# A value projection behind the statistics, a barrier less, and a permutation product on another engine

## The chip, the cores and the metric

The kernel runs on the 8 cores of one Trainium2 chip. Each core computes two of the 16 sequences on its own; no core reads what another writes. The metric is the device time of the slowest core, in microseconds (us). Lower is better.

Each core has TensorE (PE, matrix products into PSUM), VectorE (DVE), ScalarE (ACT), GpSimd (POOL), SyncE (SP), and 16 DMA engines that they share for transfers. Every engine works through its own instructions in the order in which they were written, and waits at semaphores for the others. DMAs that are issued by GpSimd stand in GpSimd's own instruction order, between its arithmetic.

## The reference

One transformer layer over x of shape (16, 2048, 1024), float32: a gated linear attention with 16 heads, a gated feed-forward part, a layer norm, then a mixture of experts in which each group of 16 tokens picks one token for every one of 64 expert slots, and a second layer norm. Cut to what matters here:

```python
def attn(x):                       # _L0_attn_ref
    h = rmsnorm(x, g_attn)
    q = l2norm((h @ Wq).reshape(B, T, 16, 64))
    k = l2norm((h @ Wk).reshape(B, T, 16, 64))
    v = (h @ Wv).reshape(B, T, 16, 64)
    alpha = sigmoid(h @ Wg).reshape(B, T, 16, 64)
    # per step t:  S = alpha_t * S + k_t v_t^T ;  o_t = S^T q_t
    x = x + gla(alpha, k, v, q) @ Wo
    h = rmsnorm(x, g_ffn)
    return x + (silu(h @ w1) * (h @ w2)) @ w3

def moe(x):                        # _L0_ffn_ref, groups of 16 tokens
    logits = einsum('...btd,des->...btes', grouped, controller) + tie
    perm = (logits == max over the tokens of the group)
    sel = einsum('...btd,...btes->...besd', grouped, perm)
    inner = relu(einsum('...besd,desf->...besf', sel, f1) + bias)
    inter = einsum('...besf,esfd->...besd', inner, f2)
    return einsum('...besd,...btes->...btd', inter, perm)

x = layernorm(x + attn(x))
x = layernorm(x + moe(x))
```

## The kernel before

A core takes its two sequences one after the other, each in two chunks of 1024 tokens, so there are four chunks. Activations and weights are held as bf16; a weight matrix is loaded anew from float32 in HBM for each chunk, by GpSimd's DMAs, into one large buffer WA whose parts are used again by the next stage. A chunk goes through four stages.

**Stage A, attention**, in four tiles of 256 tokens (16 tiles in all). A tile is transposed (L325), normed (L338 to L360), and projected. `proj_mm` (L375) makes one 128-row piece of a projection from 8 matmuls of 128x256; a projection is 8 such pieces, written in turn to the two halves of the PSUM banks PA and PB. Q and K are copied out by ScalarE (L386), then V (L391). The statistics follow: ScalarE squares the 16 pieces of Q and K (L399), TensorE sums each with a 16-column matmul into the bank PS (L403), VectorE bounds the sums (L412), and ScalarE forms the inverse norms by a logarithm and an exponential for q and for k (L415, L419). Then comes the gate: for each of 8 pieces a projection with Wg (L375), a copy out by VectorE (L452), an exponential and a logarithm on ScalarE (L455, L459), a scan (L464) and a dozen small operations to and fro between VectorE and ScalarE; `gate_tail` multiplies Q and K with the result. After that the recurrence over 64-token steps (L551 to L637), which is the first reader of V, and the projection with Wo (L650).

**Stage B, feed-forward**, in four tiles, with w1 (L729), w2 (L743) and w3 (L758), and an addition of each piece to the chunk's activations on VectorE (L763). Then a barrier: TensorE, VectorE and ScalarE each wait for all work of the others up to there.

**Layer norm and choice**: per 512 tokens a square of all activations (L773), sums on TensorE (L778, L782), scaling (L815, L819); then the logits (L843), their maximum and the permutation matrix (L858, L867), and another barrier (`pc_`).

**Experts**, in four blocks of 16 slots. At the start of a block its weights are loaded: f1 by 8 DMAs of 256 KB (L261), f2 by one of 2 MB (L883), into one of two buffers in turn. The loads of blocks 0 and 1 wait for the barrier `pc_` alone; those of blocks 2 and 3 wait until TensorE has finished the block before. All waits stand in GpSimd's order. Then, for each 128-token step tt, VectorE forms a permutation block from two products (L894), TensorE selects with it (L905), and VectorE and ScalarE copy the result (L913, L918). The 16 experts follow (L939, L947, L963, L970). Last comes the scatter, eight steps: SyncE's DMAs bring the expert outputs of a step into a staging buffer (`emit_stage`, L988; two buffers), `scat_prep` (L1007) forms the two permutation products again, has them transposed by TensorE (L1015) and copied by VectorE (L1018), and TensorE multiplies (L1033), two halves of 512 columns into PR and PS, which VectorE adds to the accumulated output (L1039 in block 0, L1045 later). Steps 0 and 1 are prepared ahead of the loop; step tt prepares and stages step tt+2 at its end. After the four blocks come the second layer norm and the stores, and the next chunk, which begins with two DMAs of its x (L306) that wait for no barrier, and with its weights, which do.

The helper `bld.emit(engine, fn, reads, writes)` appends an operation to an engine's list ("t" TensorE, "v" VectorE, "s" ScalarE, "p" GpSimd's arithmetic, "g" GpSimd's DMAs, "y" SyncE's DMAs) with the waits that its operands ask for. "p" and "g" share one list.

Of the kernel before, what the change touches and what calls it, by code (L numbers as in the profile page):

```python
# [29 lines left out]
NKC = D // 128  # L30
# [127 lines left out]
def build_nc():  # L158
# [27 lines left out]
    YT = sbt("YT", [128, NTT * 1024], BF16)  # L186
# [42 lines left out]
    rCN = Reg()  # L229
# [56 lines left out]
    for seq in range(SPC):  # L286
        for ch in range(NCH):
# [28 lines left out]
            for ti in range(NPT):  # L316
# [54 lines left out]
                def proj_mm(wn, mc):  # L371
                    nm, pt_, c0 = accs[na[0] % 4]
                    na[0] += 1
                    sl = rPB[nm[:2]]
                    bld.emit("t", [lambda e, kc=kc, mc=mc, wn=wn, pt_=pt_, c0=c0: e.matmul(  # L375
                        pt_[:, c0:c0 + 256], wsl(wn, kc, mc * 128, 128),
                        YT[:, A_H + kc * 256:A_H + (kc + 1) * 256],
                        start=(kc == 0), stop=(kc == NKC - 1)) for kc in range(NKC)],
                        reads=[rh, reg(rWA, wn)], writes=[sl])
                    return sl, pt_, c0  # L380

                sq_toks = {}
                for wn, dst, rdst in (("Wq", A_QH, rqh), ("Wk", A_KH, rkh)):
                    for mc in range(NKC):
# [3 lines left out]
                            reads=[sl], writes=[rdst])  # L388
                for mc in range(NKC):
                    sl, pt_, c0 = proj_mm("Wv", mc)  # L390
                    bld.emit("s", lambda e, pt_=pt_, c0=c0, mc=mc: e.copy(  # L391
                        YT[:, A_VF + mc * 256:A_VF + (mc + 1) * 256], pt_[:, c0:c0 + 256]),
                        reads=[sl], writes=[rvf])
                sstat = rPB["PS"]
# [15 lines left out]
                for which, sc0, ro0 in (("q", 0, 256), ("k", 256, 768)):  # L410
# [9 lines left out]
                        RB[0:16, rb0:rb0 + 256], ROWS[0:16, ro0 + 256:ro0 + 512], AF.Exp, scale=-0.5),  # L420
                        reads=[rmx], writes=[rrb])

                gcols = []
# [345 lines left out]

            pb = bld.barrier(extra=dbg_toks)  # L770
            for lam in range(NLN):
# [103 lines left out]
            for blk in range(NEB):  # L875
# [122 lines left out]
                def scat_prep(tt2):  # L998
                    if tt2 >= NTT:
# [6 lines left out]
                    rP_ = reg(rSC, "P" if par2 == 0 else "P1")  # L1006
                    bld.emit("p", [lambda e, tt2=tt2, blk=blk, parity=parity, pdst=pdst: e.tensor_tensor(  # L1007
                        SC[:, pdst + parity * 64:pdst + parity * 64 + 64].rearrange("p (g j) -> p g j", j=8),
# [4 lines left out]
                        ALU.mult) for parity in range(2)],  # L1013
                        reads=[rpt, rCN], writes=[rP_], extra=pc_)
                    bld.emit("t", lambda e, pdst=pdst, tb2=tb2: e.transpose(  # L1015
# [147 lines left out]
```

How the kernel before makes its waits and increments, by code:

```python
    def _wait(self, eng, pe, v):  # L68
        if self.waited[eng].get(pe, 0) >= v:
            return
        self.waited[eng][pe] = v
        sem = self.sems[pe]
        self.ops[eng].append(lambda e, sem=sem, v=v: e.wait_ge(sem, v))
# [17 lines left out]
    def emit(self, eng, fns, reads=(), writes=(), extra=()):  # L91
# [10 lines left out]
        for r in reads:  # L102
            _add(need, r.wtok)
        for w in writes:
            _add(need, w.wtok)
            need.extend(w.rtoks)
        if eng == "p":
            self.waits("g", need)
            sem = self.sems["p"]
            for i, fn in enumerate(fns):
                if i == len(fns) - 1:
                    self.ops["g"].append(lambda e, fn=fn, sem=sem: fn(e).then_inc(sem, 1))
                else:
                    self.ops["g"].append(fn)
            self.cnt["p"] += 1
# [3 lines left out]
            for w in writes:  # L119
                w.wtok = tok
                w.rtoks = []
            return tok
        self.waits(eng, need)
        if eng in ("g", "y"):
            lane = self._dma_lane(eng)
            sem = self.sems[lane]
            self._wait(eng, lane, self.cnt[lane])
            for fn in fns:
                self.ops[eng].append(lambda e, fn=fn, sem=sem: fn(e).then_inc(sem, 16))
            self.cnt[lane] += 16 * len(fns)
            tok = (lane, self.cnt[lane])
        else:
# [1 line left out]
            for i, fn in enumerate(fns):  # L134
                if i == len(fns) - 1:
                    self.ops[eng].append(lambda e, fn=fn, sem=sem: fn(e).then_inc(sem, 1))
                else:
```

## Time and profile before

| | us |
|---|---|
| median of 2 runs | 6949.83 (6940.85 to 6958.8) |
| the profiled execution, its own time | 6946.03 |
| its span, first to last instruction, on the slowest core (core 6) | 6944.5 |
| spans of the eight cores | 6861.0 to 6944.5 |
| mean granted TensorE clock of the cores, as a share of full speed | 0.657 to 0.661 |

| engine, slowest core | busy us | share of the span | instructions |
|---|---|---|---|
| TensorE matmuls | 3601.4 | 52% | 23296 |
| TensorE weight loads | 2236.2 | 32% | 23312 |
| VectorE | 2577.5 | 37% | 7654 |
| ScalarE | 1280.5 | 18% | 4201 |
| GpSimd | 618.5 | 9% | 1276 |

How to read it: the span is cut from the first to the last instruction of one profiled execution, and times in rows count from its start. L375 is line 375 of the kernel. A row of a timeline gives start and duration in us, the engine, the line, the operation, the tile written and the tiles read, how many instructions were merged (x8), and in brackets how long the engine had been idle and what ended that. A granted clock of 1.00 is TensorE's upper level (2.4 GHz), 0.50 its lower one (1.2 GHz). Busy time is an average over stages with different limits; the chain of work that ended last is followed back from the last instruction through whatever released each step.

### The profile page before, as it was taken

The page shows a single profiled execution, that of the slowest core. Times are in us where ns is not written, and L with a number is a line of the kernel's source. Part 1 is how long each engine was busy: PE and PEld are TensorE (multiplying, and loading weights), DVE is VectorE, ACT ScalarE, POOL GpSimd, SP SyncE. Part 2 cuts the span into 40 slices and gives each one's busy share as a digit, 9 for nine tenths or more (in the row PEclk, how much of TensorE's full clock was granted, in tenths as well). Part 3 has the DMA queues.
Part 4 walks back from the last instruction along what each step waited for, and adds up shares of the span by engine and source line. Part 5 has one row for each costly group of instructions (what it writes and reads, how often), then busy time and mean ns, then how long its engine had stood idle before and what let it go on. Part 6 is the DMA issues. An engine that isn't in the chain of part 4 may idle for free.

```text
span 6944.5 us, 81490 instructions; the slowest of 8 cores (6861.0 to 6944.5 us)
## 1 busy us (share of the span) xinstructions
PE 3601.4 (52%) x23296; PEld 2236.2 (32%) x23312; DVE 2577.5 (37%) x7654; ACT 1280.5 (18%) x4201; POOL 618.5 (9%) x1276
## 2 busy tenths in 40 slices
PE   3554456555355445655535544665544555376553
PEld 1332245322133224532223322453222233255321
DVE  1444412344444441234444444113444344411445
ACT  2222210100222221011022222111102222211110
POOL 2000100010100010001010001000102000100010
PEclk8665589755566658875556665897555666598655
DMA  4000150134400015013340001401433000230133
GB/s 72 4 1 1 17 94 1 22 60 70 90 4 1 1 17 94 1 25 67 61 88 4 1 1 30 81 1 25 73 64 80 4 1 1 48 63 1 27 71 73
DMA packets 113416, 249.01 MB, mean 36 GB/s; under 512 B 11824, under 2 KB 11856, under 8 KB 112992
## 3 DMA queue, kind: packets, MB, share of 16 engines
q0 software_dynamic: 89952, 193.46, 16.6%
q1 hardware_dynamic: 23040, 50.34, 3.3%
q8 instruction: 211, 3.46, 0.2%
q14 instruction: 213, 1.74, 0.1%
HBM read 386.63 MB, written 16.78 MB: 58 GB/s over the span
## 4 chain that ended last, share of the span: by engine, by line
PE 39%; DVE 21%; DMA 15%; issue 12%; ACT 8%; POOL 2%; SPq 1%; DVEq 1%; another core or an unknown queue 1%; ACTq 0%; POOLq 0%
DMA SCb<-WA 6%; DMA WA<-f 4%; PE PA L375 3%; PE PB L375 3%; DVE STATE L637 2%; DMA WA<-w 2%; DVE SCb L577 2%; PE PDB L963 2%; PE PC L939 2%; PE PA L939 2%; DVE SFf L632 2%; PE PA L729 1%; PE PG L963 1%; PE PB L729 1%; PE PC L758 1%
## 5 line engine op out<-in xcount | busy, mean ns | idle before, releaser
L375 PE MATMUL PA<-YT,WA 128*128 128x256 bf16 x2048 | 348.7, 327 | 254.9 <-DVE SFf L452 103.2
L375 PE MATMUL PB<-YT,WA 128*128 128x256 bf16 x2048 | 333.5, 317 | 258.2 <-DVE SFf L452 194.5
L375 PEld LDWEIGHTS PA<-YT,WA 128*128 128x128 bf16 x2048 | 218.9, 113 | 365.5 <-issue 314.0
L375 PEld LDWEIGHTS PB<-YT,WA 128*128 128x128 bf16 x2048 | 216.7, 111 | 361.0 <-issue 311.8
L637 DVE SCALAR_TENSOR_TENSOR STATE<-STATE,SFf 64x64 bf16<-64x64 bf16 x1024 | 288.0, 281 | 63.9 <-DVE SFf L632 3.6
L441 POOL TENSOR_TENSOR YT<-YT,SCb 128x256 bf16<-128x256 bf16 x256 | 165.5, 667 | 1571.7 <-ACT SCb L516 1144.8
L748 DVE TENSOR_TENSOR YT<-YT,PDB 128x256 bf16<-128x256 bf16 x96 | 40.4, 421 | 711.0 <-PE PDB L743 711.0
L970 DVE CAST WA<-PDB 64x512 bf16<-64x512 f32 x256 | 174.9, 683 | 316.7 <-PE PDB L963 314.6
L412 DVE TENSOR_SCALAR rows<-PS 16x256 f32<-16x256 f32 x32 | 11.9, 407 | 710.0 <-PE PS L403 710.0
L1033 PE MATMUL PR<-SCb 128*128 128x512 bf16 x112 | 65.4, 584 | 327.5 <-DMA SCb<-WA 323.5
L963 PE MATMUL PDB<-WA,SCb 64*64 64x512 bf16 x256 | 160.5, 627 | 95.3 <-DMA WA<-f 85.8
L729 PE MATMUL PA<-YT,WA 128*128 128x256 bf16 x768 | 125.6, 318 | 160.6 <-DMA WA<-w 109.9
L261 POOL DMA_DIRECT2D WA<-f x128 | 68.9, 570 | 1554.6 <-DVE SCb L894 1429.3
L918 ACT CAST WA<-PB 128x512 bf16<-128x512 f32 x128 | 75.0, 586 | 706.4 <-PE PB L905 706.4
L541 POOL COPY SCb<-YT 64x256 bf16<-64x256 bf16 x256 | 101.2, 395 | 985.8 <-PE PC L614 959.7
L580 PE MATMUL PS<-YT,SCb 128*128 128x64 bf16 x256 | 54.2, 212 | 251.4 <-DVE SCb L577 251.4
L1033 PEld LDWEIGHTS PR<-SCb 128*128 128x128 bf16 x128 | 13.3, 104 | 494.8 <-issue 494.8
L970 DVE CAST WA<-PG 64x512 bf16<-64x512 f32 x256 | 172.4, 674 | 0.2
L1007 POOL TENSOR_TENSOR SCb<-SCb,kbdP 128x64 bf16<-128x64 bf16 x256 | 68.8, 290 | 1124.9 <-PE PTB L1015 800.3
L1045 DVE TENSOR_TENSOR SBs<-SBs,PR 128x512 bf16<-128x512 bf16 x96 | 66.0, 688 | 266.5 <-PE PR L1033 183.1
L580 PE MATMUL PG<-YT,SCb 128*128 128x64 bf16 x256 | 54.1, 211 | 206.4 <-DVE SCb L577 206.4
L963 PE MATMUL PG<-WA,SCb 64*64 64x512 bf16 x256 | 160.6, 627 | 0.0
(237 smaller groups left out, 8371.1 us busy)
## 6 DMA issues: line engine op xcount, KB each, us to landing
WA<-w POOLq DMA_DIRECT2D x64, 684.0 KB, 37.2
WA<-f POOLq DMA_DIRECT2D x128, 256.0 KB, 8.5
WA<-f POOLq DMA_DIRECT2D x16, 2048.0 KB, 21.0
SCb<-WA SPq DMA_DIRECT2D x256, 128.0 KB
WA<-w POOLq DMA_DIRECT2D x84, 256.0 KB, 52.0
XS<-x POOLq DMA_DIRECT2D x32, 512.0 KB, 8.8
y<-SFf SPq DMA_DIRECT2D x32, 512.0 KB
WA<-Wq POOLq DMA_DIRECT2D x32, 256.0 KB, 11.4
```

The costliest lines, as they stand in the source:

```text
L375: bld.emit("t", [lambda e, kc=kc, mc=mc, wn=wn, pt_=pt_, c0=c0: e.matmul(pt_[:, c0:c0 + 256], wsl(wn, kc, mc * 128, 128), YT[:, A_H + kc * ...
L441: bld.emit("p", lambda e, mc=mc, dst=dst, toff=toff: e.tensor_tensor(YT[:, dst + mc * 256:dst + (mc + 1) * 256], YT[:, dst + mc * 256:dst ...
L541: bld.emit("p", [lambda e, hp=hp, hh=hh: e.tensor_copy(SC[p64(hh), S_KBD:S_KBD + 512].rearrange("p (c n) -> p c n", n=128)[:, :, hh * 64:( ...
L577: bld.emit("v", lambda e, g=g: e.tensor_tensor(SC[:, g["vbd"]:g["vbd"] + 128], g["scb"][:, 256:384], CN["bdm"][:, :], ALU.mult), reads=[sl ...
L580: bld.emit("t", lambda e, hp=hp, cc=cc, g=g: e.matmul(g["scb"][:, 0:C], SC[:, S_KBD + cc * 128:S_KBD + (cc + 1) * 128], YT[:, A_QH + hp * ...
L632: bld.emit("v", lambda e, base=base, cc=cc, g=g, puc0=puc0: e.tensor_scalar(SF[:, F_PUT:F_PUT + 64], g["pub"][:, puc0:puc0 + 64], SF[:, ba ...
L637: e.scalar_tensor_tensor(STT_[p64(hh), hp * 128 + hh * 64:hp * 128 + (hh + 1) * 64], STT_[p64(hh), hp * 128 + hh * 64:hp * 128 + (hh + 1) ...
L729: bld.emit("t", [lambda e, kc=kc, mc=mc, pt_=pt_, c0=c0, rows=rows: e.matmul(pt_[0:rows, c0:c0 + 256], wsl("w1", kc, mc * 128, rows), YT[: ...
L939: bld.emit("t", [lambda e, kc=kc, j=j, buf=buf, parity=parity, jj=jj, pbase=pbase, pcb=pcb: e.matmul(pcb[pbase:pbase + ESZ, (j % 4) * 128: ...
L963: bld.emit("t", lambda e, j=j, buf=buf, parity=parity, jj=jj, half=half, pt_=pt_, pbase=pbase: e.matmul(pt_[0:64, 0:512], SC[pbase:pbase + ...
L970: tk = bld.emit("v", lambda e, parity=parity, jj=jj, half=half, pt_=pt_: e.tensor_copy(WA[p64(parity), OFF["inter"] + jj * 1024 + half * 5 ...
L1033: bld.emit("t", lambda e, half=half, pt_=pt_, stoff=stoff, tdst=tdst: e.matmul(pt_[:, 0:512], SC[:, tdst:tdst + 128], SC[:, stoff + half * ...
```

## The change

Three edits.

1. The eight pieces of the V projection and their copies on ScalarE are written after the statistics and the inverse norms of Q and K, ahead of the gate. Before, they stood between K's projection and the statistics. The same instructions, in another order.
2. The barrier between stage B and the layer norm is dropped; the operations there keep the waits that their operands ask for.
3. The two permutation products of `scat_prep` are made by VectorE instead of GpSimd. Their explicit wait for the barrier `pc_` goes with that.

```diff
-                for mc in range(NKC):
-                    sl, pt_, c0 = proj_mm("Wv", mc)
-                    bld.emit("s", lambda e, pt_=pt_, c0=c0, mc=mc: e.copy(
-                        YT[:, A_VF + mc * 256:A_VF + (mc + 1) * 256], pt_[:, c0:c0 + 256]),
-                        reads=[sl], writes=[rvf])
                 sstat = rPB["PS"]
...
                         RB[0:16, rb0:rb0 + 256], ROWS[0:16, ro0 + 256:ro0 + 512], AF.Exp, scale=-0.5),
                         reads=[rmx], writes=[rrb])
+
+                for mc in range(NKC):
+                    sl, pt_, c0 = proj_mm("Wv", mc)
+                    bld.emit("s", lambda e, pt_=pt_, c0=c0, mc=mc: e.copy(
+                        YT[:, A_VF + mc * 256:A_VF + (mc + 1) * 256], pt_[:, c0:c0 + 256]),
+                        reads=[sl], writes=[rvf])
...
-            pb = bld.barrier(extra=dbg_toks)
+            pb = list(dbg_toks)
             for lam in range(NLN):
...
-                    bld.emit("p", [lambda e, tt2=tt2, blk=blk, parity=parity, pdst=pdst: e.tensor_tensor(
+                    bld.emit("v", [lambda e, tt2=tt2, blk=blk, parity=parity, pdst=pdst: e.tensor_tensor(
...
-                        reads=[rpt, rCN], writes=[rP_], extra=pc_)
+                        reads=[rpt, rCN], writes=[rP_])
```

(`dbg_toks` is empty in these runs.)

## Rows read from the trace of the kernel before

**Rows 1.** The page: the chain that ended last, share of the span by engine

```profile
PE 39%; DVE 21%; DMA 15%; issue 12%; ACT 8%; POOL 2%; SPq 1%; DVEq 1%; another core or an unknown queue 1%; ACTq 0%; POOLq 0%
```

**Rows 2.** Timeline of GpSimd, expert stage of the first chunk

```profile
1362.67 4.27 POOL L261 DMA_DIRECT2D WA<-f  x8 [357.26 <-DVE SCb L894]
...
1442.98 0.54 POOL L1007 TENSOR_TENSOR SCb<-SCb,kbdP 128x64 bf16<-128x64 bf16 x2 [1.93 <-PE PG L1015]
...
1444.29 3.71 POOL L261 DMA_DIRECT2D WA<-f  x7 [0.17 <-issue]
...
1725.26 1.49 POOL L306 DMA_DIRECT2D XS<-x  x2
```

**Rows 3.** Windows: length, busy by engine (instructions), PEclk, DMA share, GB/s

```profile
1393.00:1424.00 31.00, 30.43 (x145) 15.76 (x145) 19.82 (x31) 4.33 (x14) 0.00 (x0) 0.50 0.00 1
1440.00:1466.50 26.50, 5.68 (x15) 1.49 (x13) 8.60 (x17) 0.00 (x0) 6.28 (x13) 0.50 0.91 157
```

**Rows 4.** Scatter matmuls, line 1033, five blocks: ns min/median/max, first and last start

```profile
L1033 PE MATMUL PS<-SCb x8: 631/631/634, 1431.8 to 1464.8; 128*128 128x512 bf16 x8
...
L1033 PE MATMUL PS<-SCb x8: 631/631/634, 1523.7 to 1549.2; 128*128 128x512 bf16 x8
...
L1033 PE MATMUL PS<-SCb x8: 631/631/634, 1713.5 to 1743.6; 128*128 128x512 bf16 x8
...
L1033 PE MATMUL PS<-SCb x8: 631/631/634, 6597.0 to 6629.8; 128*128 128x512 bf16 x8
...
L1033 PE MATMUL PS<-SCb x8: 631/634/634, 6868.3 to 6893.5; 128*128 128x512 bf16 x8
```

**Rows 5.** The chain that ended last, in order of time: start, us, what

```profile
1366.87 26.06 DMA WA<-f
...
1425.59 5.67 DMA SCb<-WA
...
5239.57 12.91 DMA WA<-Wq
```

**Rows 6.** Timelines of VectorE and TensorE: selection (1466), and one scatter step

```profile
1466.49 0.35 DVE L894 TENSOR_TENSOR SCb<-SCb,kbdP 128x64 bf16<-128x64 bf16 x2
...
1532.31 0.69 DVE L1045 TENSOR_TENSOR SBs<-SBs,PS 128x512 bf16<-128x512 bf16 x1
...
1533.67 0.58 PE L1033 MATMUL PR<-SCb 128*128 128x512 bf16 x1 [1.72 <-DMA SCb<-WA]
```

**Rows 7.** Groups by line: busy us, mean ns | idle time before them

```profile
L773 DVE TENSOR_TENSOR SCb<-SBs 128x4096 bf16<-128x4096 bf16 x8 | 18.3, 2292 | 0.8
```

**Rows 8.** Windows of TensorE, second tile: length, busy (instructions), PEclk, DMA

```profile
298.10:308.48 10.38, 7.78 (x66) 1.00 0.00 0
...
312.25:317.18 4.93, 3.53 (x11) 0.53 0.02 3
```

**Rows 9.** Timeline of TensorE, projections Q and K of the second tile

```profile
274.99 1.87 PE L375 MATMUL PA<-YT,WA 128*128 128x256 bf16 x8 [4.11 <-DVE YT L360]
...
287.82 1.04 PE L375 MATMUL PA<-YT,WA 128*128 128x256 bf16 x8
...
297.23 1.03 PE L375 MATMUL PB<-YT,WA 128*128 128x256 bf16 x8 [0.66 <-ACT YT L386]
```

**Rows 10.** Timeline of ScalarE, second tile: last inverse norm, first gate exponential

```profile
319.18 0.41 ACT L419 ACTIVATE rowsb<-rows 16x256 bf16<-16x256 f32 x1
319.69 0.42 ACT L455 ACTIVATE SFf<-SFf 128x256 f32<-128x256 f32 x1
```

**Rows 11.** Timelines of TensorE and ScalarE, first tile of first and last chunk

```profile
94.08 1.03 PE L375 MATMUL PB<-YT,WA 128*128 128x256 bf16 x8 [0.66 <-ACT YT L386]
...
122.96 0.42 ACT L455 ACTIVATE SFf<-SFf 128x256 f32<-128x256 f32 x1 [0.64 <-DVE SFf L452]
...
5274.70 1.03 PE L375 MATMUL PB<-YT,WA 128*128 128x256 bf16 x8 [0.66 <-ACT YT L386]
...
5298.16 0.42 ACT L455 ACTIVATE SFf<-SFf 128x256 f32<-128x256 f32 x1 [0.64 <-DVE SFf L452]
```

## The prediction

> **What bounds the kernel now.** I read the core view first: the eight cores end within 1.2% of each other at the same granted clock, so the slowest core stands for all. Then the chain of work that ended last [rows 1]: no engine owns it. TensorE has 39%, VectorE 21%, DMA 15%. An edit is therefore worth what it does in its own stage, and I went through the stages that the diff touches: GpSimd's timeline, the DMA share by window, the scatter matmuls, and the projections of stage A.
>
> In the expert stage the reader should see an order of work and what it costs. GpSimd issues block 0's nine loads from 1362.67 us, but block 1's, which depend on nothing newer, only at 1443.5 to 1448.9, because the permutation products (L1007) stand ahead of them and are paced by the scatter; the last runs at 1442.98 [rows 2]. In between, the DMA engines stand at a share of 0.00 for 31 us, and then at 0.91 while block 1's load runs beside the staging copies of block 0's scatter [rows 3]. That scatter pays: its eight steps last 33.0 us from first to last (1431.8 to 1464.8), block 1's 25.5. Block 3 shows the same with the next chunk's two x loads, which GpSimd reaches at 1725.26 [rows 2]: 30.1 us. In the last chunk no x load follows, and block 3 takes 25.2 [rows 4]. The nine quiet blocks lie between 25.1 and 25.5 us, mean 25.35.
>
> **The change, part by part.**
>
> *Products from GpSimd to VectorE: what GpSimd gains.* It no longer stops for the products, so block 1's loads go out right behind block 0's, and the x loads right behind block 3's. Block 0's last load lands 26.06 us after its issue at 1366.87, at 1392.9 [rows 5]; block 1's equal bytes, at that pace, land some 26 to 30 us later, at 1419 to 1423, inside the idle window and before the staging, whose first copy starts at 1425.59 [rows 5]. So block 0 falls to the quiet length: 33.0, 32.4, 32.4 and 32.8 in the four chunks (first and last in [rows 4]) less 25.35 each is 29.2 us. Block 3 falls in three chunks, from 30.1, 32.0 and 30.2 (first in [rows 4]): 16.2 us. Together **-45.4**. Blocks 2 and 3 gain nothing at their start: their loads wait for TensorE's last matmul of the block before, which is not changed. Bounds: all of it, or nothing.
>
> *What VectorE pays.* The same pair of products is already there in the selection stage: 0.35 us [rows 6]. In the scatter, the products for step tt+2 now stand behind step tt's two additions, and behind them stand the transpose on TensorE and, in TensorE's order, the matmuls of step tt+1. For an even tt that is tight: the second addition starts at 1532.31, the products follow 0.6 us later as at 1466.49 and end at about 1533.3, and the next matmul starts at 1533.67 now [rows 6]. The transpose has 0.4 us to start and stream, and I take 0.05 us lost per such step: three in each of 16 blocks, 48 steps, **+2.4**. From below 0; from above the transpose's whole 0.4 us in series, +19. After an odd tt the next matmul comes over 4 us later, which covers it. Block start: the first two products now follow the last expert copy on VectorE, under the first staging copy's 5.67 us [rows 5]; nothing is late unless that copy takes under 2.5 us.
>
> *The dropped barrier.* VectorE, TensorE and ScalarE no longer wait at the layer norm. The last addition of stage B already waits for TensorE's last matmul, and the first norm operations read that addition's output. The eight big squares (four follow the barrier) found 0.8 us of idle time ahead of them in all [rows 7]. **0**, at most -0.8.
>
> *The value projection, moved behind the statistics.* Now the order is Q, K, V, squares with their matmuls, then the gate. TensorE runs V at 2.4 GHz (granted 1.00), and during the sparse statistics matmuls, for which ScalarE's squares set the pace, the grant falls to 0.53 [rows 8]. The gate's projection then starts at 1.2 GHz, but only its first tile is on the chain, since VectorE and ScalarE pace the rest. After the change V meets the low clock. In the second tile: K's last projection ends at 298.26 (297.23 + 1.03). The statistics take 8.70 us from the end of a projection to the start of the next (308.48 to 317.18, the edges in [rows 8]), so V starts at 306.96. Eight projections that begin at the low clock take 12.83 us (274.99 to 287.82, the first at 1.87, the last at 1.04) [rows 9]; other tiles gave 12.9 to 13.4, and I take 13.1. V's copies also queue behind four logarithms and exponentials on ScalarE, which end 2.4 us after the statistics [rows 10] where V's first copy would be ready at 2.0: +0.4. The gate then starts at 320.5 at the high clock, 1.04 + 0.10 to its VectorE copy, 0.42 + 0.10 for that, and the first gate exponential runs at 322.1 where it now runs at 319.69 [rows 10]: +2.4. Twelve such tiles: +28.9.
>
> The first tile of a chunk differs, because V's weights are late there and the statistics now fill that wait. First chunk: K ends at 95.11, +8.70 + 13.1 + 0.4 + 1.65 = 118.96 against 122.96 now, -4.0. Last chunk, where V did not wait: K ends at 5275.73, 5299.6 against 5298.16, +1.4 [rows 11]. The two between come to -1.9 and -1.7. All four: -6.2. So V is **+22.7**. Bounds: if V kept the high clock, each of 16 tiles is 2.7 us better (13.1 less the 10.38 it takes now, [rows 8]), -21; if V never left the low clock, eight at 1.87 us and their waits are some 17 us, +85. I stay near the row that is the same work after a slow stretch.
>
> A rule of the Trainium skill, page "TensorE: Matmul & The Clock Gate", section "HAM oscillation — how this bites in real kernels", ties the fall of the clock to unbroken idle gaps of TensorE. In the statistics TensorE has no long gap, it is busy 3.53 of the 4.93 us in which the grant falls [rows 8], so row and rule part; by the rule V would stay at the high clock and the sum would be 6886 us, that of the first rival below.
>
> **The sum.** -45.4 + 2.4 + 0 + 22.7 = -20.3 us. Against the profiled execution's 6946.0 this gives 6925.7. The median of the runs shown lies 3.8 higher, so I forecast **6929 us**, 0.3% less. A measurement of this kernel can tell about 2% (139 us) from no change.
>
> **Rivals.**
> *The clock stays up in V.* The V term is -21 in place of +22.7: 6929 - 43 = **6886**. For it: the statistics would now be followed by dense work at once. Against: the gate's first projection, right behind the same statistics, now runs at the low clock, and Q starts there too, at 1.87 us [rows 9].
>
> *The staging does not get faster*, because the copies are bound by something other than the loads, or the early loads run late into the scatter: 6929 + 45 = **6974**. For it: block 1's load would end only 2 to 6 us before the staging. Against: the nine quiet blocks agree within 0.4 us, and the last chunk's block 3 has everything but the x loads.
>
> *Slower: the two blocks' loads share the queue from the start.* If block 1's bytes take turns with block 0's rather than follow them, block 0's last load lands up to 25 us later in each of four chunks, and TensorE waits there already: 6929 + 100 = **7029**. It decides as soon as block 0's loads lose more than 5 us each. For it: both are nine transfers spread over 16 engines. Against: four more matrices were issued behind the last chunk's Wq, and its 4 MB still landed 12.91 us after their last issue [rows 5]. The Trainium skill ("DMA: Bandwidth & Descriptors", section "Two DMAs through the same engine are not ordered") says that within a queue of one engine descriptors start in order, but nothing orders transfers across the engines; the first half goes with that row, the second leaves this rival open.
>
> *The products cost a full turn.* Every step of the 96 loses 0.6 us, as the pair, the semaphore and the transpose in series: +58, **6985**. Against: staging, not VectorE, is what the scatter waits for.
>
> **How the numbers follow.** Chances: forecast 0.64 (own range 6905 to 6955, from +-10 us in V, +-6 in the staging and 10 from run to run); clock up 0.11; staging no faster 0.09; shared queue 0.07; products in series 0.04; others 0.05. Eight in ten lie between **6890 and 6980**: the lower end reaches most of the way to 6886, the upper end past 6974, and it leaves out the shared queue and half of the clock's case. None of the cases reaches 2%: faster 0.03, same 0.93, slower 0.04.
>
> **What would show it.** Right: block 1's loads are issued at about 5 us behind block 0's; scatter spans of 25 to 26 us in all 16 blocks; the V projection's first three tiles at 1.87 us and the first gate exponential some 2.4 us later per tile, except in first tiles. Wrong: f2 of block 0 landing well past 26 us after issue; odd scatter steps that wait for the transpose; V at 1.04 us from its first tile on. Longer waits for the loads of blocks 2 and 3, should the cores' loads meet differently, would upset the sum without touching a step.

## The result, and the profile after

The changed kernel takes **6923.58 us** (median, 6909.04 to 6945.06) beside 6954.27 us for the kernel before, timed in the same series; the ratio is **0.9944, interval 0.9932 to 0.9956**. It is 0.6% less time, inside the 2% that were called "same", and 5.4 us from the forecast of 6929. The profiled execution took 6911.38 us. How much of this was understood, and how much was luck, is the matter of the rest: the sum of the prediction was -20.3 us, and the two profiled executions lie 34.6 us apart.

The core view of the changed kernel (span, granted TensorE clock), slowest and fastest core:

```profile
core 4: 6909.8 us, clock 0.664
...
core 6: 6837.9 us, clock 0.666
```

and the page's shares of the chain that ended last, which answer to [rows 1]:

```profile
PE 40%; DVE 22%; DMA 13%; issue 12%; ACT 9%; POOL 2%; DVEq 1%; SPq 1%; ACTq 0%; another core or an unknown queue 0%; POOLq 0%
```

DMA's share fell from 15% to 13%, TensorE's and VectorE's rose by 1% each. That is where to look first: something that waited for transfers no longer does. GpSimd's timeline in the first expert stage of the changed kernel shows it, beside [rows 2]:

```profile
1364.18 4.28 POOL L261 DMA_DIRECT2D WA<-f  x8 [357.19 <-DVE SCb L895]
1368.40 0.96 POOL L884 DMA_DIRECT2D WA<-f  x1
1369.28 4.33 POOL L261 DMA_DIRECT2D WA<-f  x8
...
1646.34 1.45 POOL L306 DMA_DIRECT2D XS<-x  x2
```

Block 1's f1 loads are issued 5.10 us behind block 0's (1364.18 to 1369.28), where 81 us lay between them before, and the two x loads go out at 1646.34, right behind block 3's weights, not at 1725.26 in the middle of its scatter. The windows of the changed kernel (length, busy by engine, PEclk, DMA share, GB/s), beside [rows 3], show the same bytes in another place:

```profile
1373.50:1424.00 50.50, 31.03 (x171) 17.91 (x172) 19.35 (x34) 6.41 (x19) 1.00 (x2) 0.50 0.95 150
1436.00:1462.00 26.00, 9.30 (x22) 2.09 (x20) 12.78 (x33) 0.00 (x0) 0.00 (x0) 0.50 0.37 66
```

The stretch in which the experts compute, where the DMA engines stood idle from 1393 on, now carries the rest of block 0's load, until 1397.39, and then block 1's 4 MB (share 0.95 over both), and the scatter of block 0 has them nearly to itself (0.37 where it was 0.91). So the scatter matmuls, line 1034 here, blocks 0 and 3 of the first chunk (columns as in [rows 4]):

```profile
L1034 PE MATMUL PS<-SCb x8: 631/631/634, 1436.2 to 1461.5; 128*128 128x512 bf16 x8
...
L1034 PE MATMUL PS<-SCb x8: 631/632/634, 1707.3 to 1732.7; 128*128 128x512 bf16 x8
```

25.3 and 25.4 us from first to last start, where it was 33.0 and 30.1. What the early loads cost block 0's own load is seen from the chain that ended last:

```profile
1368.40 28.99 DMA WA<-f
...
1430.06 5.63 DMA SCb<-WA
```

Block 0's last load lands 28.99 us after its issue where it took 26.06 [rows 5], although as many bytes again were issued right behind it. But these rows are of two cores, 4 and 6, and in the kernel before the same landing took 21.4 to 26.2 us from core to core. The mean of the eight cores in this chunk rose from 23.9 to 25.2 us, over all four chunks from 20.7 to 21.1. Block 1's last load lands 46.7 us after its issue, at some 1420 us, inside the predicted 1419 to 1423 and ahead of the first staging copy at 1430.06.

The other part of the change, second tile of stage A, is in the timelines of TensorE (first three and a later line, then the gate) and ScalarE, beside [rows 9, 10]:

```profile
304.18 1.89 PE L375 MATMUL PA<-YT,WA 128*128 128x256 bf16 x8
307.00 1.87 PE L375 MATMUL PA<-YT,WA 128*128 128x256 bf16 x8 [0.93 <-ACT YT L420]
308.66 1.86 PE L375 MATMUL PB<-YT,WA 128*128 128x256 bf16 x8
311.18 1.03 PE L375 MATMUL PB<-YT,WA 128*128 128x256 bf16 x8 [0.66 <-ACT YT L420]
...
317.19 1.04 PE L375 MATMUL PA<-YT,WA 128*128 128x256 bf16 x8
```

```profile
306.19 0.41 ACT L414 ACTIVATE rowsb<-rows 16x256 bf16<-16x256 f32 x1
306.51 0.34 ACT L420 CAST YT<-PA 128x256 bf16<-128x256 f32 x1
...
318.86 0.42 ACT L456 ACTIVATE SFf<-SFf 128x256 f32<-128x256 f32 x1 [0.70 <-DVE SFf L453]
```

and in the windows of TensorE there (length, busy, PEclk, DMA), beside [rows 8]:

```profile
296.00:304.10 8.10, 4.77 (x16) 0.75 0.00 0
304.10:311.10 7.00, 5.49 (x25) 0.55 0.00 0
311.10:317.20 6.10, 4.69 (x41) 1.00 0.01 3
```

V runs its first three pieces at 1.2 GHz (1.86 to 1.89 us) and the rest at 2.4 (1.03), its first copy waits behind the last exponential (306.19), and the gate meets the high clock. These are the steps the prediction laid down.

**Where the time went, stage by stage.** For each core I cut the span of the profiled execution at fixed instructions and took the mean over the eight cores, all four chunks summed: stage A from a chunk's first normed activations to those of stage B (L358 to L700 of the kernel before), stage B from there (L702) to the first square of the layer norm (L773). This is steadier than the slowest core alone. The columns are the kernels that follow below; "path" is the mean from the first Q projection to the first gate exponential, in tiles 1 to 3 of a chunk / in the first tiles. "Core mean" is the mean span of the eight cores over all runs of a kernel, with a standard error of 1.3 to 4.5 us; "before" has one for each of the three series in which the experiments ran. The products alone, run once more, have no row: in that profiled execution four cores were granted a clock of 0.646, below all others here, so that only its scatter and its core mean are used, which stands in experiment 1.

| kernel | ratio to before (interval) | stage A, us | path, us | stage B, us | scatter block 0 | scatter block 3 | core mean, us |
|---|---|---|---|---|---|---|---|
| before | 1 | 3165.0 | 45.03 / 47.97 | 1709.8 | 130.3 | 116.7 | 6922.2, 6925.1, 6919.4 |
| after | 0.9944 (0.9932 to 0.9956) | 3180.6 | 46.86 / 46.24 | 1702.6 | 101.9 | 101.5 | 6887.0 |
| after, once more | 0.9957 (0.9941 to 0.9974) | 3180.6 | 46.90 / 46.15 | 1707.7 | 101.9 | 101.3 | 6889.9 |
| products alone | 0.9960 (0.9945 to 0.9975) | 3174.4 | 45.23 / 48.02 | 1715.0 | 101.9 | 101.5 | 6884.9 |
| V alone | 1.0007 (0.9998 to 1.0015) | 3179.1 | 46.87 / 46.42 | 1712.2 | 131.0 | 115.5 | 6931.1 |
| V alone, once more | 1.0010 (0.9997 to 1.0024) | 3176.8 | 46.81 / 46.43 | 1718.0 | 130.0 | 116.7 | 6931.9 |
| barrier alone | 1.0011 (0.9999 to 1.0024) | 3171.8 | 45.17 / 48.56 | 1711.1 | 131.4 | 116.1 | 6928.7 |
| V put back | 0.9929 (0.9917 to 0.9942) | 3171.3 | 45.20 / 47.96 | 1709.6 | 102.2 | 101.4 | 6874.0 |
| V put back, once more | 0.9930 (0.9907 to 0.9953) | 3170.3 | 45.24 / 47.27 | 1701.9 | 102.2 | 101.5 | 6876.5 |
| loads ahead, products on GpSimd | 0.9951 (0.9930 to 0.9973) | 3169.4 | 45.20 / 48.16 | 1712.5 | 103.4 | 101.4 | 6883.8 |
| after, TensorE kept busy | 0.9951 (0.9936 to 0.9966) | 3178.3 | 45.95 / 47.91 | 1716.4 | 102.4 | 101.5 | 6888.3 |
| V between the statistics | 0.9820 (0.9806 to 0.9834) | 3087.0 | 40.37 / 42.11 | 1714.3 | 103.3 | 101.4 | 6800.5 |
| the same, four banks | 0.9571 (0.9544 to 0.9597) | 2904.0 | 30.60 / 38.40 | 1719.3 | 102.2 | 101.3 | 6613.6 |

### The profile page after: what moved, and what is told of

It reads as the page before. It is cut to its first block, busy times and chain, and to the rows that moved or that the text cites. A ratio compares the mean times of both kernels' runs of the same rounds, so it can differ in the third digit from the quotient of the medians.

```text
span 6909.8 us, 81025 instructions; the slowest of 8 cores (6837.9 to 6909.8 us)
## 1 busy us (share of the span) xinstructions
PE 3603.2 (52%) x23312; PEld 2226.4 (32%) x23312; DVE 2622.5 (38%) x7910; ACT 1280.8 (19%) x4201; POOL 551.0 (8%) x1020
## 4 chain that ended last, share of the span: by engine, by line
PE 40%; DVE 22%; DMA 13%; issue 12%; ACT 9%; POOL 2%; DVEq 1%; SPq 1%; ACTq 0%; another core or an unknown queue 0%; POOLq 0%
DMA SCb<-WA 5%; DMA WA<-f 4%; PE PA L375 3%; PE PB L375 3%; DVE STATE L638 2%; DVE SCb L578 2%; DMA WA<-w 2%; PE PDB L964 2%; PE PC L940 2%; PE PA L940 2%; DVE SFf L633 2%; PE PA L730 2%; PE PG L964 1%; PE PC L759 1%; PE PB L730 1%
## 5 line engine op out<-in xcount | busy, mean ns | idle before, releaser
L730 PE MATMUL PA<-YT,WA 128*128 128x256 bf16 x768 | 120.7, 309 | 157.6 <-DMA WA<-w 106.8
L940 PE MATMUL PC<-WA 128*64 128x64 bf16 x1024 | 139.2, 291 | 30.7 <-issue 10.5
L612 PE MATMUL PA<-SCb 128*128 128x64 bf16 x256 | 57.2, 223 | 186.6 <-DVE STATE L638 186.6
```

What stands on the lines that cost most here:

```text
L730: bld.emit("t", [lambda e, kc=kc, mc=mc, pt_=pt_, c0=c0, rows=rows: e.matmul(pt_[0:rows, c0:c0 + 256], wsl("w1", kc, mc * 128, rows), YT[: ...
L940: bld.emit("t", [lambda e, kc=kc, j=j, buf=buf, parity=parity, jj=jj, pbase=pbase, pcb=pcb: e.matmul(pcb[pbase:pbase + ESZ, (j % 4) * 128: ...
```

## The experiments

**1. The products alone.** The kernel before, with the third part of the change only:

```diff
-                    bld.emit("p", [lambda e, tt2=tt2, blk=blk, parity=parity, pdst=pdst: e.tensor_tensor(
+                    bld.emit("v", [lambda e, tt2=tt2, blk=blk, parity=parity, pdst=pdst: e.tensor_tensor(
...
-                        reads=[rpt, rCN], writes=[rP_], extra=pc_)
+                        reads=[rpt, rCN], writes=[rP_])
```

> The kernel before with the products alone moved from GpSimd to VectorE; the order of V and the barrier are as before. Theory: all of the gain comes from this part, because the loads of blocks 1 and of the next chunk are no longer queued behind products that wait for staged data. Blocks 0 and 3 then scatter at 25.2 to 25.6 us per token tile like blocks 1 and 2, the two stages lose 43 us in sum, ratio to the kernel before 0.9938 (6911 us beside 6954). Rival A: the gain of 38.7 us (ratio 0.9944) holds a part of some 11 us that came from elsewhere (barrier or V order); then this kernel still gives the 43 us, and what the other kernels give differs. Rival B: products are on the path of the odd scatter steps at a full turn of VectorE; then the stages lose less than 25 us, ratio above 0.9964.

Measured 0.9960 (0.9945 to 0.9975), 28 us less. The stages did what was expected: scatter of block 0 from 130.3 to 101.9, of block 3 from 116.7 to 101.5 us, together 43.6 less, to within 0.1 of what the whole change does there. Rival B is out. But the whole run gained less than the stages, 38 us at most by the interval: the slowest core of this execution (core 4) spent 1735.8 us in stage B where the eight cores' mean was 1715.0. The core mean fell by 37 us (6922.2 to 6884.9). It was run again:

> The kernel with the products alone moved, once more. The first time it stood at 0.9960 (0.9945 to 0.9975), less than the 43 us that its own scatter stages lost, and the kernel with products and barrier stood at 0.9929. Theory: the barrier does nothing, the difference lies in the first tile of the second stage, whose weight loads differ from execution to execution by core (1694 to 1736 us for the four second stages of one core), and the slowest core sets the time; then it comes out between 0.993 and 0.996 with scatter stages at 101.5 to 102 us per block again. Rival: the barrier has a price of 20 us once the products are moved; then 0.996 again or above.

Measured 0.9948 (0.9930 to 0.9967), 36 us less; scatter of the two blocks at 102.0 and 101.4 us. The core mean fell by 40 us (6925.1 to 6884.9). The ratio lies inside the range of the theory, but its interval does not exclude a price of the barrier of some 10 to 15 us once the products are moved (experiment 4).

**2. V alone.** The kernel before, with the loop over Wv moved behind the statistics as in the change.

> The kernel before with the V projection alone moved behind the statistics; products on GpSimd and barrier as before. Theory by the stages of the two profiles: the twelve tiles 1 to 3 take 1.8 us more each from the first Q product to the first gate exponential, the four first tiles less, in sum 16 us more, ratio 1.0023 (6970 us). The sum of the prediction would give 22.7 us more, ratio 1.0033 (6977 us). Rival: what stage B and block 2 showed less (some 11 us) belongs to this edit, because a projection that ends later starts the later loads at other times; then the whole is 5 us more, ratio 1.0007 (6959 us), and the stages of B are the shorter ones in this profile too.

> The kernel before with V alone moved, once more. Theory: 14 us over the kernel before, ratio 1.0020; the first time it was 1.0007 (0.9998 to 1.0015). Rival: 1.0005 and below again, that is, over a whole run the move costs less than its stage shows, because the other cores and the weight loads take some of it back.

Measured 1.0007 (0.9998 to 1.0015) and 1.0010 (0.9997 to 1.0024), 5 to 7 us more, with intervals that reach from nothing to 17. The path is 46.87 and 46.81 us in tiles 1 to 3 against 45.03 before: the loss per tile that the change shows, to 0.06 us. The expectation's rival, that stage B is the shorter one for it, falls: stage B took 1712.2 and 1718.0 us. So the move costs time, as forecast in sign, but not the 22.7 us. The core mean shows the price more clearly than the slowest core does: it rose by 9 and by 12.5 us (6922.2 to 6931.1, 6919.4 to 6931.9), each with a standard error of some 2.

**3. The barrier alone.**

```diff
-            pb = bld.barrier(extra=dbg_toks)
+            pb = list(dbg_toks)
```

> The kernel before with the barrier ahead of the layer norm alone taken away. Theory: no wait ends on it, 0 us, ratio 1.0000. Rival: the 11 us that the changed kernel saved beside the scatter (7 in the second stage, 3 in the wait for block 2) come from here, since the weight loads of the experts no longer wait for all engines; ratio 0.9984 (6943 us), with the wait at the selection of block 2 shorter by about 1 us in each of four chunks.

Measured 1.0011 (0.9999 to 1.0024): no gain (the core mean is 6.5 us higher, with a standard error of 3), and the stage around the layer norm takes 276.6 us where it took 276.0. From block 2's first selection to its first matmul with f2, a stretch that ends on the block's loads, it takes 101.8 us in sum where it took 101.0, so the rival falls as well.

**4. The changed kernel with V put back.** Products and barrier as changed, order Q, K, V, statistics as before.

> The changed kernel with the V projection put back between Q/K and the statistics; barrier and products as changed. Theory: the V move is a loss of 16 us, so this is faster than the changed kernel by 16 us, ratio to the kernel before 0.9921 (6899 us). By the prediction's term of 22.7 us it would be 0.9911 (6892 us). Rival: the V move is paid back in the second stage (5 us net or nothing), so this stands at 0.9937 to 0.9944, level with the changed kernel.

> The changed kernel once more, on the same chip as the three below, so that the price of V's place can be read over whole runs. Theory: 0.9944 to 0.9960, with the scatter stages at 101.5 to 102 us per block and 46.9 us in the tiles 1 to 3 from the first Q product to the first gate exponential; what its first profile saved beside the scatter (7 us in the second stage, 3 us in the wait for block 2) is not there again, since these waits belong to the execution and not to the edit. Rival: they belong to the edit, and the second stage stands at 1703 us and block 2's wait at 97.6 us again.

> The changed kernel with V put back between Q/K and the statistics, once more. Theory: V behind the statistics costs 1.7 us in each of twelve tiles and gives back 6.5 us in the four first ones, 14 us net, so this stands 14 us under the changed kernel of the same call (0.0020 of the ratio). Rival: the V move is worth nothing over a whole run, level within 0.0010.

Measured 0.9929 (0.9917 to 0.9942) and, beside the changed kernel on the same chip, 0.9930 (0.9907 to 0.9953) against 0.9957 (0.9941 to 0.9974). V's place costs the changed kernel 0.0015 and 0.0027 of the ratio, 10 and 19 us; the intervals of a pair overlap, the sign is the same both times. On the core mean it is 13 us both times (6887.0 against 6874.0, 6889.9 against 6876.5), with standard errors of 3 and 5. The changed kernel, run once more, had the same paths and scatters, stage B at 1707.7 and block 2's stretch at 98.9 us, between its first values (1702.6 and 97.6) and those of before (1709.8 and 101.0), which decides for neither reading of these two.

Three kernels with the products' gain keep the barrier (0.9960, 0.9948, 0.9951), two with V early drop it (0.9929, 0.9930): 16 us apart on the mean of the ratios and 9 us apart on the core means (6883.8 to 6884.9 against 6874.0 and 6876.5), while dropping the barrier alone brought nothing. No stage of the profiles shows this difference; the waits for loads differ by as much from one execution to the next. It stays open.

**5. Loads ahead, products still on GpSimd.** Is it the engine or the queue? The kernel before, with block 1's loads and the next chunk's first x loads written ahead of the products:

```diff
-            for blk in range(NEB):
+            def blk_load(blk):
...
+            for blk in range(NEB):
...
+                if blk == 0:
+                    blk_load(0)
+                    blk_load(1)
+                elif blk >= 2:
+                    blk_load(blk)
+                if blk == NEB - 1 and (seq, ch) != (SPC - 1, NCH - 1):
...
+                    emit_xload(0, sq2, ch2 * TC)
+                    emit_xload(1, sq2, ch2 * TC)
...
```

> The kernel before with the products left on GpSimd, and the loads that stood behind them emitted ahead instead: block 1's right behind block 0's, the next chunk's first two x tiles right behind block 3's loads. Theory: what cost the scatter its 45 us was the place of those DMA issues in GpSimd's queue (it issues them late, beside the staging), not the engine that makes the products. Then blocks 0 and 3 scatter at 25.2 to 25.6 us per token tile here too, the two stages lose 43 us, level with the kernel that moves the products alone (ratio 0.9940 to 0.9960). Rival: the products themselves are slow on GpSimd beside VectorE's work; then the scatter of blocks 0 and 3 stays at 29 us and more, ratio 1.000.

GpSimd's timeline of this kernel (L1025 are the products):

```profile
1363.87 4.27 POOL L261 DMA_DIRECT2D WA<-f  x8 [353.42 <-DVE SCb L912]
1368.07 0.97 POOL L885 DMA_DIRECT2D WA<-f  x1
1368.95 4.32 POOL L261 DMA_DIRECT2D WA<-f  x8
...
1435.87 0.54 POOL L1025 TENSOR_TENSOR SCb<-SCb,kbdP 128x64 bf16<-128x64 bf16 x2 [7.00 <-PE PTB L1033]
1438.62 0.54 POOL L1025 TENSOR_TENSOR SCb<-SCb,kbdP 128x64 bf16<-128x64 bf16 x2 [2.21 <-PE PG L1033]
```

and its scatter matmuls, blocks 0 and 3 of the first chunk:

```profile
L1051 PE MATMUL PS<-SCb x8: 631/634/634, 1434.6 to 1460.0; 128*128 128x512 bf16 x8
...
L1051 PE MATMUL PS<-SCb x8: 631/634/634, 1711.6 to 1736.9; 128*128 128x512 bf16 x8
```

The products still run on GpSimd, paced by the scatter as before, and the scatter takes 25.4 and 25.3 us. Ratio 0.9951 (0.9930 to 0.9973), level with the products alone, and so is the core mean. The gain was not the faster engine, which is worth 1.5 us of the 43.6 at most (block 0 at 103.4 against 101.9): it was a DMA issue that stood behind waiting arithmetic in the same queue.

**6. TensorE kept busy through the statistics.** The changed kernel, with two matmuls more behind each statistics matmul, into a bank whose contents nobody reads then; the output does not depend on them.

```diff
+                        bld.emit("t", [lambda e, mc=mc, kd=kd: e.matmul(
+                            PC[:, 0:256], wsl("Wv", kd, mc * 128, 128),
+                            YT[:, A_H + kd * 256:A_H + (kd + 1) * 256],
+                            start=True, stop=True) for kd in range(2)],
+                            reads=[rh, reg(rWA, "Wv")], writes=[rPB["PC"]])
```

> The changed kernel, with two more matmuls of 256 columns after each statistics matmul, into a bank that nothing reads then: only TensorE's activity in the statistics changes, nothing is computed from them. Theory: the V pieces behind the statistics take 1.88 us in place of 1.04 because the granted clock has fallen there; with TensorE kept busy the clock stays at full, four pieces save 0.8 us each at most, and from the first Q product to the first gate exponential a tile takes 45.0 us in place of 46.86, 30 us less over 16 tiles, ratio to the kernel before 0.990. Rival A: ScalarE's copies behind its logarithms and exponentials set the pace of V, not the clock; then 46.9 us stays, ratio 0.9944. Rival B: the extra matmuls themselves lengthen the statistics (7.46 us now) by more than V gains; ratio above 0.9950.

The windows of TensorE's stage here, on core 4 (length, busy of PE, PEld, DVE, ACT, POOL, then PEclk, DMA share, GB/s): the statistics, then V. And the first V pieces on TensorE:

```profile
298.60:307.60 9.00, 8.42 (x49) 3.31 (x50) 0.08 (x1) 6.57 (x17) 0.00 (x0) 1.00 0.01 2
307.60:319.70 12.10, 8.56 (x74) 6.64 (x71) 0.66 (x2) 4.41 (x12) 0.00 (x0) 1.00 0.00 0
```

```profile
307.57 1.04 PE L375 MATMUL PA<-YT,WA 128*128 128x256 bf16 x8
310.16 1.03 PE L375 MATMUL PA<-YT,WA 128*128 128x256 bf16 x8 [1.55 <-ACT YT L425]
311.03 1.04 PE L375 MATMUL PB<-YT,WA 128*128 128x256 bf16 x8
```

The grant stays at 1.00 and V's pieces take 1.04 us from the first on. So the clock part of the V term is real. It is not all of it: with the fast pieces, TensorE waits 1.55 us for the first copy, which stands behind the logarithms and exponentials on ScalarE. From the end of the statistics to the first gate exponential it takes 13.30 us in place of 14.82; the statistics themselves grew from 7.46 to 8.03, and the path fell by 0.9 us, half of what I expected. The first tiles lose it again, 47.91 against 46.24 us, and the view of TensorE's waits in the first tile of core 4 says why (us in total, times, longest):

```profile
PE PC L404 <- DMA WA<-Wv: 2.1, 1, 2.1
```

The added matmuls read Wv, so the wait for Wv that the changed kernel hides under the statistics is back. That shows the prediction's first-tile term from the other side. In all 0.9951 (0.9936 to 0.9966): no gain over the changed kernel.

**7. V between the statistics.** If TensorE is idle in the statistics and the clock falls because of it, V belongs there. One V piece behind every second statistics matmul, copied by VectorE:

```diff
+                        if mc % 2 == 1:
+                            vm = (0 if wn == "Wq" else 4) + mc // 2
+                            sl, pt_, c0 = proj_mm("Wv", vm)
+                            bld.emit("v", lambda e, pt_=pt_, c0=c0, vm=vm: e.tensor_copy(
+                                YT[:, A_VF + vm * 256:A_VF + (vm + 1) * 256], pt_[:, c0:c0 + 256]),
+                                reads=[sl], writes=[rvf])
...
```

The loop over Wv behind the statistics is gone.

> The changed kernel with V neither ahead of the statistics nor behind them but between: one V piece after every second statistics matmul, its copy out of PSUM by VectorE, which has nothing to do there. Theory: TensorE is idle for most of the statistics' 7.46 us, so V (8 pieces of 1.04 us at full clock) lies there; statistics and V together take about 10.5 us, and a tile takes 24.6 + 10.5 + 2.9 = 38.0 us from the first Q product to the first gate exponential in place of 46.86: 142 us less over 16 tiles, ratio to the kernel before 0.974 (6781 us). Rival: the clock stays low in the mixed stretch and the pieces take 1.88 us; then 17.5 us for the stretch, 45.0 us per tile, 30 us less, ratio 0.990.

The window of the statistics with V in them, and three lines of TensorE in it, on core 4:

```profile
295.80:307.50 11.70, 9.76 (x72) 5.78 (x72) 2.96 (x7) 5.29 (x15) 0.00 (x0) 1.00 0.01 1
```

```profile
296.38 1.05 PE L375 MATMUL PA<-YT,WA 128*128 128x256 bf16 x8
297.36 0.39 PE L398 MATMUL PS<-SCb,khsel 128*16 128x256 bf16 x2
298.22 1.03 PE L375 MATMUL PA<-YT,WA 128*128 128x256 bf16 x8 [0.47 <-DVE YT L407]
```

Granted 1.00 throughout, pieces at 1.03 to 1.05 us, V all but hidden: ratio **0.9820** (0.9806 to 0.9834), 125 us less than before and 89 less than the changed kernel. The path is 40.37 us where I had expected 38.0. The stretch takes 11.3 us and not 10.5, as every second piece waits half a microsecond for the copy of the piece before it, whose result lies in the other half of the same bank; and behind it come 4.5 us and not 2.9, as the last piece's copy stands on VectorE ahead of the bound on the sums. The edit also takes V's copies from ScalarE to VectorE; what that is worth by itself was not tested.

**8. Four banks.** The last wait, tested by itself: each piece in a bank of its own, four in turn. The four banks also serve the projection with Wo, which takes its places from the same list.

```diff
-                accs = [("PA0", PA, 0), ("PA1", PA, 256), ("PB0", PB, 0), ("PB1", PB, 256)]
+                accs = [("PA0", PA, 0), ("PB0", PB, 0), ("PC0", PC, 0), ("PD0", PD, 0)]
```

> The kernel with V between the statistics, and besides each projection piece in a PSUM bank of its own, four in turn, in place of two halves of two banks. Theory: what paces the pieces at full clock is that a piece waits for the copy of its bank's other half (0.66 us on every second piece, behind 1.03 and 1.04 us); with four banks that wait goes, Q and K save some 5 us per tile and V and the gate some 1 to 2 us, 16 tiles save 80 to 110 us, ratio to the kernel before 0.966 to 0.971. Rival: ScalarE's copies, at 0.87 us apart, or the clock set the pace; then 0.982 stays.

TensorE in the Q projection and in the mixed stretch:

```profile
266.33 1.04 PE L375 MATMUL PA<-YT,WA 128*128 128x256 bf16 x8
267.20 1.04 PE L375 MATMUL PB<-YT,WA 128*128 128x256 bf16 x8
...
278.46 1.05 PE L375 MATMUL PA<-YT,WA 128*128 128x256 bf16 x8
279.44 0.38 PE L398 MATMUL PS<-SCb,khsel 128*16 128x256 bf16 x2
```

Pieces now follow each other at 0.87 us (266.33 to 267.20) with no idle time named ahead of them, so that a pair takes 1.74 us where it took 2.57 before. From Q to the statistics it takes 17.2 us in place of 24.5, the statistics with V 9.5 in place of 11.3, and the whole kernel **0.9571** (0.9544 to 0.9597): 6654.44 us, the best of this study. My 80 to 110 us were too few; it saved 173 more than experiment 7. I had counted one wait of 0.66 us on every second piece at full clock; Q and K became 7.3 us per tile shorter and not 5, and the projection with Wo, which I had left out, gave 3.3 us per tile more (12.5 to 9.2). The Trainium skill, page "PSUM — Partial Sum Buffer", section "PSUM bank collisions raise a hardware error", says to guard PSUM by bank and not by address. The kernel before does that, and the rows agree with what follows from it: a half bank is no second buffer.

## Why the prediction was right, and where it was not

**Products: right in mechanism and size.** Block 0's scatter lost 28.4 us (predicted 29.2), block 3's 15.2 (16.2). Experiments 1 and 5 show that it is this and nothing else, and that the cause is the order in GpSimd's queue. VectorE's price, taken at +2.4 us, was nothing: blocks 1 and 2, which have no gain to hide it, scatter at 101.6 and 101.4 us where they took 101.6 and 101.5. The timeline of step 1 in the changed kernel's first block shows how close it is, and step 3 is like it:

```profile
1437.92 0.35 DVE L1008 TENSOR_TENSOR SCb<-SCb,kbdP 128x64 bf16<-128x64 bf16 x2
1438.53 0.27 PE L1016 MATMUL PTB<-kident,SCb 128*128 128x128 bf16 x1 [1.69 <-DVE SCb L1008]
1438.84 0.58 PE L1034 MATMUL PR<-SCb 128*128 128x512 bf16 x1
...
1445.94 0.26 PE L1016 MATMUL PTB<-kident,SCb 128*128 128x128 bf16 x1 [1.58 <-DVE SCb L1008]
1446.17 0.59 PE L1034 MATMUL PR<-SCb 128*128 128x512 bf16 x1
```

The odd steps 1, 3 and 5 do start right behind the transpose, which the prediction had named as a sign of being wrong. But the staging would have released them at nearly the same time: from the second half of step 0 to the first of step 1 it takes 2.63 us here (1436.21 to 1438.84) and took 2.46 in the quiet block 1 before (1523.68 to 1526.14), and between steps 2 and 3 it is 2.44 against 2.47 (1443.73 to 1446.17, 1531.20 to 1533.67). The even steps wait for staging as before, and over the eight nothing is lost.

**The shared queue: rightly left as a rival.** It needed block 0's loads to lose 5 us each. On the mean of eight cores and four chunks the last one lands 20.5 to 21.1 us after its issue in the four kernels without early loads and 21.1 to 21.9 us in the ten with them, in the means 20.8 and 21.6; the wait for block 0's first f2, four chunks in sum, grew by 1.6 us in the first profile of the changed kernel and by 1.6 to 4.6 in the others with early loads. So nearly all of the early bytes queue behind the older ones. The row that the prediction set against this rival was weaker than it says: in the trace the last chunk's Wq is eight DMAs of 256 KB, half of the bytes of a block's loads, and of the four matrices behind it only Wk, Wv and the first three DMAs of Wg had been issued when it landed.

**The barrier: 0 was right** for the kernel before. For the kernel with the products moved it is not settled (experiment 4).

**V: right in sign and steps, too large in sum.** Along the traced tile the arithmetic held: from the first Q projection to the first gate exponential it now takes 46.95 us (271.91 to 318.86) where it took 44.70 (274.99 to 319.69), 2.25 more, and 2.4 was predicted. The mean over the twelve tiles of eight cores is 1.83 (45.03 to 46.86): **the step that failed is the multiplication of one tile by twelve**. That tile was 0.3 us quicker than the mean before, as its Q projection took 12.83 us where the tiles of that core took 13.1 in the mean, so its gap was wider. The first tiles gave back 6.9 us (6.2 predicted), as V's wait for its weights went under the statistics. Twelve by 1.83 less 6.9 is +15.1, and the whole of stage A shows +15.7 where 22.7 was predicted. Even this is on the high side: six executions with V early (without the second one of experiment 1) spend 3165.0 to 3174.4 us in stage A, mean 3170.4, and the one behind the prediction was the quickest of them; four with V late spend 3176.8 to 3180.6, mean 3179.3, which is 9 us more. The paths of the same ten executions give 13.5 us (1.68 more in each of twelve tiles, 1.68 less in each of four first ones), and the core means of whole runs 9, 12.5, 13 and 13. So V's place costs **9 to 14 us** of a run.

**The clock: the row was right.** The rival "the clock stays up" would have given 6886 us. The grant fell to 0.75 in the statistics and stood at 0.55 in V's first pieces, after 4.77 us of work in 8.10, with no pause over 1 us. The rule of the Trainium skill that the prediction weighed (page "TensorE: Matmul & The Clock Gate", section "HAM oscillation — how this bites in real kernels") would have kept it up; the measurement decides against it here. Experiment 6 shows the other half: with more work in the same stretch it does not fall.

**The rest of the time was not in any step.** The two first profiles differ by -36.5 us on the mean of the cores: scatter -43.6, stage A +15.7, stage B -7.2, the four blocks' waits for loads -2.3, and +0.9 in all else. Stage B is not touched by the change, and over the thirteen executions of the table it lies between 1701.9 and 1719.3 us in no order of the edits. So the forecast was near for two reasons: its gain was sized to 2 us, and a V term that was 8 to 14 us too large stood against a baseline that came out 4.4 us higher: 6949.83 for the two runs shown, 6954.27 for the series. The second is luck. Nor do the parts add up on the core means: the products alone took off 37 to 40 us and V's place costs 9 to 13, while the whole change took off some 35; the 9 us that experiment 4 leaves open lie in between.

## What to carry to other kernels

Before moving arithmetic off an engine, look at what stands behind it in that engine's queue: a DMA issue that depends on nothing, held up by a product that does, was worth 43 us here, and writing the issue earlier gives the same with no engine changed. A stretch in which one engine waits for another is the place to put independent dense work, not beside it: V between the statistics took some 75 us less than V ahead of them, where V behind them took 9 to 14 us more. Count the buffers between a matmul and its copy in banks: where a bank is guarded as a whole, as here, its two halves are one buffer. Two banks in halves paced the projections Q, K, V and Wo of stage A, and four banks were worth 173 us.

## What the runs showed of the hardware

Two things I had not expected. A 4 MB load issued right behind another of 4 MB hardly delayed it: 21.6 us from the last issue to the landing in place of 20.8, on the mean of eight cores, four chunks and fourteen executions. And stage B sets the time of the slowest core more than stage A: in the execution of the kernel before the eight cores spend from 1684.8 to 1727.3 us in stage B and from 3153.7 to 3177.3 in stage A, and in both the four with the most are the four that end last. The page's group of its first matmuls (changed kernel, slowest core) tells what they wait for:

```profile
L730 PE MATMUL PA<-YT,WA 128*128 128x256 bf16 x768 | 120.7, 309 | 157.6 <-DMA WA<-w 106.8
```

106.8 us of a run are waits for the weights of that stage, which all eight cores load at about the same time. Which core gets them late changes from run to run; why was not tested.
